# A sandwich layer on eight cores: the second normalisation folded into the residual add, and the last output tiles finished one at a time

### What does this kernel compute?

```python
def _layernorm(x, axis=-1, eps=1e-5):
    m = jnp.mean(x, axis=axis, keepdims=True)
    v = jnp.var(x, axis=axis, keepdims=True)
    return (x - m) / jnp.sqrt(v + eps)
...
# attn: a diagonal complex state-space scan with 32 states, u: [4, 4096, 2048]
Bu = jnp.einsum('bld,nd->bln', u.astype(jnp.complex64), B_bar)
_, xs = jax.lax.associative_scan(op, (a, Bu), axis=1)
y = 2.0 * jnp.real(jnp.einsum('bln,dn->bld', xs, C_tilde)) + D * u
...
# ffn: weights are integers 0..255 with a zero point and a scale per row
W = (wq.astype(jnp.float32) - ZERO_POINT) * scale[:, None]
gate = _silu(x @ Wg.T); up = x @ Wu.T      # 2048 -> 5632
ffn = (gate * up) @ Wd.T                   # 5632 -> 2048
...
x = x + _layernorm(attn(_layernorm(x)))
x = x + _layernorm(ffn(_layernorm(x)))
```

### What does the change do?

In the y stage the second normalisation is no longer applied by an instruction of its own. Only its factor 1/sd goes in, inside the residual add, which becomes one scalar_tensor_tensor; the offset is left out of x1 (a constant per row, which the next normalisation removes), kept in `dcol`, and added back in the bias of the last normalisation. The y and x1 buffers become three each, x1 is computed one slot earlier, its normalisation and transposition come one slot later, and ScalarE copies out all four quarters of the transposes.

For X = 1 the last column group runs hidden blocks 0 to 23 over all eight tiles as before, and then, tile by tile, blocks 24 to 43. The statistics, the normalisation and the store of a tile follow two tiles behind its eviction. The work on the outputs of X = 0 (`tail_tile`) comes after a block's product in VectorE's list, no longer ahead of it.

```diff
-    ybuf_p = [vf32(96, 2048), vf32(104, 2048)]
-    x1buf = [vf32(128, 2048), vf32(136, 2048)]
+    ybuf_p = [vf32(96, 2048), vf32(104, 2048), vf32(112, 2048)]
+    x1buf = [vf32(128, 2048), vf32(136, 2048), vf32(0, 2048)]
+    dcol = vf32(198.0, 16)
...
# ScalarE, y stage
-        for sl in range(NT + 5):
-            k = sl - 1
+        for sl in range(NT + 7):
+            k = sl - 5
+            if 0 <= k < NT:
+                C.wait(s, f"xlnc_{k}")
+                if k >= 1:
+                    C.wait(s, f"xntr_{k-1}")
+                C.inc(s.activation(xnbuf[:, :], x1buf[k % 3][:, :], ...
+                      mark=f"xnapply_{k}")
+            k = sl
             if 0 <= k < NT:
                 C.wait(s, f"ymm_{k}")
-                if k >= 2:
-                    C.wait(s, f"x1_{k-2}")
+                if k >= 3:
+                    C.wait(s, f"x1_{k-3}")
...
-                C.inc(s.activation(ybuf_p[k % 2][:, :], ybuf_p[k % 2][:, :],
-                                   AF.Identity, scale=rsy_p[k % 2],
-                                   bias=nmy_p[k % 2]), "s", mark=f"ln2_{k}")
...
-            k = sl - 5
+            k = sl - 6
             if 0 <= k < NT:
                 C.wait(s, f"xntr_{k}")
                 if k >= 9:
                     C.wait(s, f"dxnw_{k-9}")
-                for gq in range(2, 4):
+                for gq in range(4):
# TensorE
-            if i >= 5:
-                xntr_block(i - 5)
+            if i >= 6:
+                xntr_block(i - 6)
...
+                if X == 1 and dg == 3:
+                    for hb in range(24):
...
+                    for ti in range(8):
+                        for hb in range(24, HB):
+                            wof = hb - 22
+                            C.inc(t.matmul(
+                                PS2[ti],
+                                Hbuf[:, hb * TH + ti * 128:
+                                     hb * TH + (ti + 1) * 128],
+                                wd_hi[:, wof * 512:(wof + 1) * 512],
+                                start=False, stop=(hb == HB - 1)), "t", ...
# VectorE, y stage
-            k = sl - 3
+            k = sl - 2
             if 0 <= k < NT:
-                C.wait(v, f"ln2_{k}")
                 C.wait(v, f"dx0_{k}")
-                if k >= 2:
-                    C.wait(v, f"dx1w_{k-2}")
-                    C.wait(v, f"xnapply_{k-2}")
+                if k >= 3:
+                    C.wait(v, f"xnapply_{k-3}")
+                    C.wait(v, f"dx1w_{k-3}")
                 C.selfwait(v, "v")
-                C.inc(v.tensor_tensor(x1buf[k % 2][:, :],
-                                      ybuf_p[k % 2][:, :],
-                                      x0buf_p[k % 2][:, :],
-                                      ALU.add), "v", mark=f"x1_{k}")
+                C.inc(v.scalar_tensor_tensor(
+                    x1buf[k % 3][:, :], ybuf_p[k % 3][:, :],
+                    rsy_p[k % 2], x0buf_p[k % 2][:, :],
+                    ALU.mult, ALU.add), "v", mark=f"x1_{k}")
...
-                for gq in range(2):
-                    C.inc(v.tensor_copy(xnev_dst(k, gq), xnev_src(k, gq)),
-                          "v", mark=(f"xnevv_{k}" if gq == 1 else None))
# VectorE, end of X = 1
+                for ti in range(8):
+                    ev_tile(X, 3, ti)
+                    C.selfwait(v, "v")
+                    C.inc(v.bn_aggr(l4mv[ti],
+                                    ln4stats[:, ti * 24:(ti + 1) * 24]),
+                          "v", mark=f"l4aggr_{X}_{ti}")
                     if ti >= 2:
+                        tail_x1(ti - 2)
+                tail_x1(6)
+                tail_x1(7)
```

More of the change, by code:

```diff
@@ L31 @@
     KEYS = ("d_par", "d_u", "d_u2", "d_u3", "d_x0", "d_x02", "d_x1w",
-            "d_x1w2", "d_x1r",
+            "d_x1w2", "d_x1w3", "d_x1r",
             "d_xnw", "d_xnw2", "d_xnr", "d_w", "d_w2", "d_wda", "d_wdl", "d_wdh", "d_yw",
@@ L326, in emit_sync @@
                 C.inc(q.dma_start(x1_spill[(i - 1) * 128:i * 128, :],
-                                  x1buf[(i - 1) % 2][:, :]),
-                      "d_x1w" if (i - 1) % 2 == 0 else "d_x1w2", 16,
+                                  x1buf[(i - 1) % 3][:, :]),
+                      ("d_x1w", "d_x1w2", "d_x1w3")[(i - 1) % 3], 16,
                       mark=f"dx1w_{i-1}")
@@ L331, in emit_sync @@
         C.inc(q.dma_start(x1_spill[(NT - 1) * 128:NT * 128, :],
-                          x1buf[(NT - 1) % 2][:, :]),
-              "d_x1w" if (NT - 1) % 2 == 0 else "d_x1w2", 16,
+                          x1buf[(NT - 1) % 3][:, :]),
+              ("d_x1w", "d_x1w2", "d_x1w3")[(NT - 1) % 3], 16,
               mark=f"dx1w_{NT-1}")
@@ L379, in emit_sync @@
             else:
-                C.wait(q, "s2e_7")
+                C.wait(q, "s2pA")
                 C.wait(q, "dyw_1_2_6")
@@ L390, in emit_sync @@
                     if ti == 0:
-                        C.wait(q, "s2e_11")
+                        C.wait(q, "s2pA")
                     elif ti == 1:
-                        C.wait(q, "s2e_15")
+                        pass
                     else:
@@ L460, in emit_gpsimd @@
                         C.wait(g, "yev_15")
+                        C.wait(g, "xnapply_14")
+                        C.wait(g, "dx1w_14")
                     else:
@@ L547, in emit_scalar @@
                         mark=(f"t1nTs_{k}" if gq == 3 else None))
-        for sl in range(NT + 5):
-            k = sl - 1
+        for sl in range(NT + 7):
[4 more added lines that the diff above has]
+                    C.wait(s, f"xntr_{k-1}")
+                C.inc(s.activation(xnbuf[:, :], x1buf[k % 3][:, :],
+                                   AF.Identity, scale=rsx_p[k % 2],
+                                   bias=nmx_p[k % 2]), "s",
+                      mark=f"xnapply_{k}")
+            k = sl
             if 0 <= k < NT:
                 C.wait(s, f"ymm_{k}")
-                if k >= 2:
-                    C.wait(s, f"x1_{k-2}")
+                if k >= 3:
+                    C.wait(s, f"x1_{k-3}")
                 for gq in range(4):
                     C.inc(s.activation(
-                        ybuf_p[k % 2][:, 512 * gq:512 * (gq + 1)],
+                        ybuf_p[k % 3][:, 512 * gq:512 * (gq + 1)],
                         pA[:, 512 * gq:512 * (gq + 1)], AF.Copy), "s",
                         mark=(f"yev_{k}" if gq == 3 else None))
+            k = sl - 1
             if 0 <= k < NT:
@@ L617, in emit_scalar @@
                                    bias=-128.0), "s", mark=f"wdhi_{X}_{dg}")
[L618 to L644, removed]
@@ new lines, in emit_scalar @@
+            if X == 0:
+                for ti in range(8):
+                    C.wait(s, f"l4aggr_{X}_{ti}")
+                    C.inc(s.activation(l4nm[ti], l4mv[ti][:, 1:2], AF.Sqrt,
+                                       bias=c_eps), "s",
+                          mark=f"l4sqrt_{X}_{ti}")
+            else:
+                for sl in range(10):
+                    if sl < 8:
+                        C.wait(s, f"l4aggr_1_{sl}")
+                        C.inc(s.activation(l4nm[sl], l4mv[sl][:, 1:2],
+                                           AF.Sqrt, bias=c_eps), "s",
+                              mark=f"l4sqrt_1_{sl}")
+                    tj = sl - 2
+                    if 0 <= tj < 8:
+                        if tj % 2 == 0:
+                            C.wait(s, f"l4c_1_{tj}")
+                            C.wait(s, f"ys_1_3_{tj}")
+                            if tj == 6:
+                                C.wait(s, "dyr_1_6")
+                            C.inc(s.activation(ybig[tj][:, :],
+                                               ybig[tj][:, :], AF.Identity,
+                                               scale=l4rs[tj],
+                                               bias=l4nm[tj]), "s",
+                                  mark=f"l4app_{tj}")
+                        else:
+                            C.wait(s, f"out_1_{tj}")
+                            C.inc(s.dma_start(
+                                out_hbm[(8 + tj) * 128:(9 + tj) * 128, :],
+                                outb2[1][:, :]), "d_out2", 16,
+                                mark=f"dout_1_{tj}")
@@ L747, in s1q0 @@
                       mark=(mk if kt == 15 else None))
-        xntr_block(11)
+        xntr_block(10)
         C.wait(t, "wconv_0_0")
         C.wait(t, "yev_15")
-        C.wait(t, "xnevv_3")
         C.wait(t, "xnevs_3")
         s1q0(wgbuf[0], pA[:, 0:512], 0, None)
-        xntr_block(12)
-        C.wait(t, "xnevv_7")
+        xntr_block(11)
         C.wait(t, "xnevs_7")
         s1q0(wgbuf[0], pA[:, 512:1024], 1, "gmm_0_0")
+        xntr_block(12)
+        s1q0(wubuf[0], pA[:, 1024:1536], 0, None)
         xntr_block(13)
-        s1q0(wubuf[0], pA[:, 1024:1536], 0, None)
+        s1q0(wubuf[0], pA[:, 1536:2048], 1, "s1mm_0_0")
         xntr_block(14)
-        s1q0(wubuf[0], pA[:, 1536:2048], 1, "s1mm_0_0")
```

(191 more changed lines are left out.)

29 lines of the change are left out of this document (4 added, 25 removed).

### Where does the old version spend its time?

One profiled execution on the slowest core, in us unless ns is written; L12 is line 12 of the kernel. 1 busy time (PEld: TensorE's weight loads), 2 busy tenths in 40 slices (PEclk: granted clock), 3 DMA queues, 4 the chain that ended last, 5 costly groups with the idle time before them and its releaser, 6 DMA issues.

```text
span 2582.3 us, 26529 instructions; the slowest of 8 cores (2567.2 to 2582.3 us)
## 1 busy us (share of the span) xinstructions
PE 2122.6 (82%) x10668; PEld 1030.7 (40%) x10668; DVE 730.8 (28%) x1438; ACT 528.2 (20%) x528; POOL 125.5 (5%) x238
## 2 busy tenths in 40 slices
PE   1555534558999999999797799999999999998880
PEld 0454513324444444444343344444444444343340
DVE  5668776661111111111101103212212211101114
ACT  2443325551000000004112201000000003132201
POOL 0000000011000000000000000000000000000000
PEclk9876755668999999999898899999999999999995
DMA  2343225563122122125212303333333323212216
GB/s 66 131 147 116 81 81 147 171 195 90 66 82 82 65 82 82 65 82 194 100 45 100 133 1 114 124 121 131 125 120 131 128 85 122 90 54 78 84 47 227
DMA packets 51580, 270.21 MB, mean 105 GB/s; under 512 B 6146, under 2 KB 6146, under 8 KB 34818
## 3 DMA queue, kind: packets, MB, share of 16 engines
q0 software_dynamic: 30528, 146.81, 16.2%
q1 hardware_dynamic: 20356, 117.51, 13.8%
q10 hardware_dynamic: 576, 4.19, 0.4%
HBM read 151.58 MB, written 47.71 MB: 77 GB/s over the span
## 4 chain that ended last, share of the span: by engine, by line
PE 77%; DVE 12%; DMA 4%; issue 3%; ACT 3%; DVEq 0%; SPq 0%; ACTq 0%; POOLq 0%; POOL 0%
PE pB L796 12%; PE pA L833 12%; PE pA L796 12%; PE pA L806 12%; PE pB L833 6%; PE pD L806 6%; PE pC L806 6%; PE pD L833 3%; PE pC L833 3%; DVE arena L983 2%; DMA ysp<-arena 1%; DVE arena L1128 1%; DMA out<-arena 1%; DVE arena L1227 1%; ACT arena L555 1%
## 5 line engine op out<-in xcount | busy, mean ns | idle before, releaser
L833 PE MATMUL pA<-arena 128*128 128x512 bf16 x1408 | 373.4, 386 | 22.6 <-DVE arena L1231 19.1
L796 PE MATMUL pB<-arena 128*128 128x512 bf16 x1408 | 313.6, 381 | 5.7 <-ACT arena L591 5.7
L796 PE MATMUL pA<-arena 128*128 128x512 bf16 x1376 | 306.9, 381 | 4.5 <-DVE arena L1231 4.5
L806 PE MATMUL pA<-arena 128*128 128x512 bf16 x1376 | 304.0, 379 | 0.0
L833 PE MATMUL pB<-arena 128*128 128x512 bf16 x704 | 216.1, 387 | 34.2 <-DVE arena L1231 34.2
L833 PEld LDWEIGHTS pA<-arena 128*128 128x128 bf16 x1408 | 139.3, 99 | 199.5 <-issue 41.4
L796 PEld LDWEIGHTS pB<-arena 128*128 128x128 bf16 x1408 | 138.2, 98 | 173.8 <-issue 9.2
L796 PEld LDWEIGHTS pA<-arena 128*128 128x128 bf16 x1376 | 135.1, 98 | 169.4 <-issue 8.8
L806 PEld LDWEIGHTS pA<-arena 128*128 128x128 bf16 x1376 | 134.8, 98 | 162.1
L1195 DVE TENSOR_SCALAR arena<-pA,arena 128x512 bf16<-128x512 f32 x88 | 62.0, 746 | 480.9 <-PE pA L806 466.1
L1227 DVE TENSOR_TENSOR arena<-pA,arena 128x512 f32<-128x512 f32 x32 | 21.7, 678 | 602.2 <-PE pA L833 602.2
(11 more groups left out here) (199 smaller groups left out, 1736.5 us busy)
## 6 DMA issues: line engine op xcount, KB each, us to landing
arena<-wg POOLq DMA_DIRECT2D x88, 512.0 KB, 3.6
arena<-wu POOLq DMA_DIRECT2D x88, 512.0 KB, 4.3
arena<-u SPq DMA_DIRECT2D x32, 1024.0 KB, 5.8
arena<-wd POOLq DMA_DIRECT2D x16, 1408.0 KB, 6.0
arena<-wd POOLq DMA_DIRECT2D x8, 2816.0 KB, 11.6
arena<-uprev SPq DMA_DIRECT2D x16, 1024.0 KB, 4.9
x1sp<-arena SPq DMA_DIRECT2D x16, 1024.0 KB, 6.2
arena<-x1sp SPq DMA_DIRECT2D x16, 1024.0 KB, 9.0
```

What stands on the lines that cost most here:

```text
L796: C.inc(t.matmul(gps[tg], wgbuf[par][:, kt * 128:(kt + 1) * 128], xnt[:, kt * TH + tg * 512: kt * TH + (tg + 1) * 512], start=(kt == 0), s ...
L806: C.inc(t.matmul(ups[tg], wubuf[par][:, kt * 128:(kt + 1) * 128], xnt[:, kt * TH + tg * 512: kt * TH + (tg + 1) * 512], start=(kt == 0), s ...
L833: C.inc(t.matmul(PS2[ti], Hbuf[:, hb * TH + ti * 128: hb * TH + (ti + 1) * 128], wsrc[:, wof * 512:(wof + 1) * 512], start=(hb == 0), stop ...
```

### How long did it take before?

| | us |
|---|---|
| time, undisturbed run | 2580.92 |
| profiled execution, time | 2583.94 |
| profiled execution, span of its slowest core | 2582.3 |
| TensorE busy | 2122.6 (82%) |
| VectorE busy | 730.8 (28%) |
| ScalarE busy | 528.2 (20%) |
| from 349 to 596 (the y stage): TensorE busy | 129.9 of 245 |
| from 2511 to 2583 (after the last matmul): TensorE busy | 0.0 of 72 |

### What was expected?

The prediction took two stretches in which TensorE waits, the y stage and the 72 us after the last matmul, as what the change shortens: 32 and about 31 us, 2581 less 63, giving 2518 us, range 2500 to 2546.

### What happened to the run time?

Change in run time: -2.7%.

The kernel became faster: the ratio of the times is 0.973, 95% interval 0.9718 to 0.9742. Over seven runs each, the median went from 2581.7 us (2580.4 to 2586.3) to 2513.9 us (2510.1 to 2514.7). All times here are of undisturbed runs, and where one profile caught a disturbed die, only cores 0 to 3 of it are read.

What follows compares the result with a forecast made beforehand.

Steps and rivals of the forecast that it cites:

- The loop in the y stage: y stage: with three buffers the copy out of pA no longer waits for the add; turn from 13.67 to about 11.3 us.
- No separate apply: y stage: named beside the three buffers as freeing the copy out of pA, with no size of its own.
- about 9.5 us of work per tile, not the limit: y stage: VectorE, relieved of two copies, has about 9.5 us of work per tile and does not limit.
- The sizes in the y stage: y stage: ten turns 24 us, first five about 15, stall about 5; drain some 55 us from 43; net 32 saved.
- a stall that is gone: y stage: a stall behind the weight loads, whose removal gives about 5 us.
- The tail: After the last matmul: first add from 2527.23 to near 2495, store rhythm unchanged, the train about 31 us earlier.
- The rival, 2549 us: Drain and tail: staging store 7 us, not 4.70, x1 loads and stores slowing each other; half the gains lost; within 2%: 0.25.

### Why was the prediction right?

**The main cause, in two parts that are nearly equal.** The stage that computes y and x1 (the y stage) fell from 247.3 to 211.1 us (median of the cores), because VectorE's residual add left the loop that limits it: a turn of that loop, one tile, went from 13.67 to 11.37 us, which is the add's 2.3 us. It took the folding of the factor into the add as well: with the factor applied by an instruction of its own, and all else as after, the stage took 230.0 us. The end after the last matmul fell from 71.9 to 38.0 us, because the row tiles of the last column group now become complete one after another and each is finished at once, so that the first final add starts 16.3 us ahead of the last matmul's end where it started 16.7 us behind it. The 1909 us between the two did not move (+0.1). The sum, 36.2 + 33.9 - 0.1 = 70.0 us, stands against a measured fall from 2581.7 to 2513.9, 67.8 us.

**The loop in the y stage: right.** The forecast was a turn of about 11.3 us, because with three buffers the copy of y out of pA no longer waits for the add two tiles back. It came to 11.37 us. With two buffers, the slot order and the split of the copies out of pB as before, and the fused add kept, the turn was 14.1 us and the stage 241.5 us, so 30.4 of the 36.2 us went with these three together. That the buffers are the link is read from the trace of that run, where the add again stands between the normalisation and the copy out of pA; no run changed the buffers alone. A tempting other reading, that the gain is the 16 x 2.08 = 33 us of ScalarE work that the change removes, falls with that run: the work was still removed there.

**"No separate apply": right to name it, with no price given.** The forecast's sum rests on the add leaving the loop and puts no price on the removed instruction. It has one. With three buffers and the factor applied by ScalarE again the stage took 18.9 us more than without. In the late turns it cost next to nothing (11.4 to 11.5 us each); it closed a second loop through VectorE's statistics, also 11.4 us long, and that bound at the start of the stage, where VectorE alone needs 8.9 to 9.5 us per tile, and delayed the drain. The two losses, 30.4 and 18.9, come to more than the gain of 36.2, so the two are not gains that add up: without either, a loop of more than VectorE's own time remains.

**VectorE "about 9.5 us of work per tile, not the limit": right late, not early.** Late in the stage of the kernel after, from one add's start at 494.58 to the end of the last small instruction ahead of the next add at 503.98, it was 9.4 us, followed by 1.97 us of waiting. In the first tiles it is the limit: the adds follow at 8.9 and 9.5 us without a wait. The Trainium skill, page "Perfetto Trace Analysis", section "Optimization Strategy", says that a gap repeating on the engine that should be saturated can mean too few buffers for the next tile. The trace agrees, with TensorE idle for 7.0 to 7.3 us ahead of a new y in the turns before the change and for 4.3 us in the shorter late turns after it.

**The sizes in the y stage: one term too small.** The forecast let the last copy out of pA start 44 us earlier and gave 12 us back in the drain, the time from that copy to the second hidden block. In the median of the cores the copy starts 46.6 us earlier. From the first tile's copy to the sixth's it takes 38.9 us where it took 56.6, 17.6 us less and not about 15: that is the term sized too small. The ten turns behind them take 113.0 us where they took 141.9, 29 us less, as forecast (24 from the shorter turn and 5 from a stall that is gone). The drain grew from 43.2 to 54.2 us, against a forecast of 43 to 55. So the stage gave 36 us and not 32. The drain's total was right in part by luck: the forecast had six tiles at 8.7 us each, and on the slowest core the first took 13.1 us, with a staging store of 10.4 us beside the last x1 stores, and the others 7.4 to 8.1 us.

**The tail: right.** The forecast moved the first final add from 2527 to about 2495, from 17 us behind the last matmul's end to some 15 us ahead of it, and kept the rhythm of the stores, 31 us in all; 33.9 us were measured. What moves the end is where the train of stores starts, as four kernels show (medians of the cores; of cores 0 to 3 in the second row):

| | first final add against the end of the last matmul | first final add to the end |
|---|---|---|
| before | +16.7 us | 54.8 us |
| interleaved finishing, matmuls in the old order | +7.2 us | 53.7 us |
| tile order, finishing behind all evictions | +5.3 us | 54.8 us |
| after (both) | -16.3 us | 54.0 us |

The train stays within 53.7 to 54.8 us whatever the rest does. Each part alone saved only about 11 of the 33.9 us (tails of 61.2 and 60.5 us); tile order without early finishing leaves complete tiles lying, and early finishing without tile order has nothing complete to finish.

**The rival, 2549 us** if the staging store took 7 us and loads and stores slowed each other in the tail, did not come about. One staging store of the drain did take 8.2 to 10.4 us, depending on the core, but the later ones took about 5 us, and the train of the tail did not grow (54.8 to 54.0 us).

What stays open: whether more than two output buffers would shorten the train. Its adds wait for earlier stores in three places (10.7 us together on the slowest core), but VectorE's own work per pair of tiles is close behind, and no run changed the number of buffers. In the y stage, what the third buffers, the slot order and ScalarE's copies out of pB are each worth is not shown; nor is the share of the earlier loads of x1 in the tail.

### What carries over to other kernels?

Follow a turn of a pipelined stage from a copy out to the same copy of the next tile, list every instruction on it, and ask which buffer puts each one there; an extra buffer, with the order of the work to match, can take out a whole link, where removing an instruction that stands beside the loop takes nothing off the turn. Then look for the next loop: here a second one of the same length lay under the first, and it took the folding to open it, and what that gave came at the start of the stage and in its drain. At the end of a kernel, reorder the last matmuls so that tiles complete one by one, and finish each at once; one without the other gave a third of the gain.

### What was not expected?

Two loops of equal length, 11.4 us each, hid one another: the apply cost next to nothing in a late turn and still 18.9 us in the stage. And the fused multiply and add over 128 x 2048 f32 elements with two SBUF inputs and a factor per row took 2.35 us, only 0.06 us more than the plain add (2.29 us), so folding the factor in was nearly free on VectorE.
